# Causal select moved to GpSimd in the first layer, three loads for its attention weights, and new orders

### Which function is being tuned?

```python
def layernorm(x): return (x - x.mean(-1)) / sqrt(x.var(-1) + 1e-5)

# x: 16 x 256 x 256; 16 heads of 16
def attn0(x):                       # attn1 is the same with a rotary embedding on q and k
    q, k, v = split(x @ W_qkv.T)
    p = softmax(causal(q @ k.T / 16))
    return (p @ v) @ W_proj.T
def ffn0(x):                        # weights are looked up: 16 values, one index per weight
    return (silu(x @ lut[gate_idx].T) * (x @ lut[up_idx].T)) @ lut[down_idx].T   # 688 wide
def ffn1(x):                        # 8 experts of 176, the best two of each token, and a shared one of 352
    p = softmax(x @ gate_w.T); comb = p where among its top 2, else 0
    y = sum_e comb[:, e] * ((silu(x @ w1[e].T) * (x @ w2[e].T)) @ w3[e].T)
    return y + (silu(x @ sw1.T) * (x @ sw2.T)) @ sw3.T

x = x + attn0(layernorm(x)) + ffn0(layernorm(x))
x = x + attn1(layernorm(x)) + ffn1(layernorm(x))
```

### What does the change do?

- The two mask products of every transposed score unit in layer 0 (STM) go; GpSimd's select runs in both layers, and PV waits for it in both.
- The attention weights of layer 0 come in as qk0 (512 KB) and v0 (256 KB) instead of qkv0 (768 KB), each with its own split, beside wo0, which is loaded later.
- The table of values (LUT) is the first DMA issued, then the indices of the first chunk, then both entries of x. Before it was x, the indices, the table.
- ScalarE runs one exponential on two elements before its first step.
- In layer 1 the remaining 48 rows of each expert are dealt out in three tiles of 16 rows from each of the eight experts; one copy of the routing weights then serves all three, and the products (CB) that expanded them go. The routing weights are spread in three DMAs.
- All five lists are new. PE's list has 11 WARM steps in both; the first ones stand elsewhere.

```diff
 ORDERS = {
     "sp": """
-        LOAD:qkv0 LOAD:wo0 STK:0:0 STK:0:1 STK:0:2 STK:0:3 LOAD:qkv1 NM:0:0 NM:0:1 STK:1:0 STK:1:1 STK:1:2 STK:1:3
+        LUT IDX:0 XL:0 XL:1 LOAD:qk0 MASKS IDENT IDX:1 LOAD:v0 IDX:2 IDX:3 LOAD:qkv1 STK:0:0 STK:0:1 STK:0:2 STK:0:3
+        NM:0:0 NM:0:1 STK:1:0 STK:1:1 LOAD:wo0 STK:1:2 NM:1:0 STK:1:3 NM:1:1 LOAD:dn1_3 LOAD:gu1_0 LOAD:gu1_1
...
     "pe": """
-        X:0 WARM:11 WARM:7 WARM:4 QK:0 WARM:0 X:1 WARM:3 V:0 MAX:0:0 MAX:0:1 MXM:0:0 WARM:13 WARM:5 MXM:0:1 MAX:0:2
+        X:0 QK:0 V:0 X:1 WARM:5 WARM:13 MAX:0:0 MXM:0:0 MAX:0:1 MXM:0:1 WARM:7 MAX:0:2 MXM:0:2 MAX:0:3 MXM:0:3 G:0:0
...
     "act": """
-        VALUE:0:0 VALUE:0:1 X:0 HI:qkv0 VALUE:0:2 VALUE:0:3 VALUE:0:4 VALUE:0:5 VALUE:0:6 VALUE:0:7 QK:0 VALUE:1:0
+        VALUE:0:0 VALUE:0:1 VALUE:0:2 VALUE:0:3 HI:qk0 VALUE:0:4 X:0 VALUE:0:5 VALUE:0:6 HI:v0 VALUE:0:7 VALUE:1:0
...
     "dve": """
-        LNS:0 BIT:0:0 DIFF BIT:0:1 LNN:0 BIT:0:2 BIT:0:3 SELECT:0:0 X:0 LO:qkv0 BIT:1:0 SELECT:0:1 LNS:1 SELECT:0:2
+        BIT:0:0 BIT:0:1 DIFF BIT:0:2 LNS:0 LNS:1 SELECT:0:0 LNN:0 SELECT:0:1 LO:qk0 X:0 BIT:0:3 SELECT:0:2 BIT:1:0
...
     "pool": """
-        LNS:0 LNS:1 WLO:0 WLO:1 WLO:2 H:0:0 H:0:1 H:0:2 H:0:3 H:1:0 H:1:1 WLO:3 H:1:2 H:1:3 LO:gu1_0 H:0:4 H:0:5
+        LNS:0 LNS:1 WLO:0 WLO:1 H:0:0 ST:0:0 ST:0:1 ST:0:2 ST:0:3 ST:0:4 ST:0:5 WLO:2 H:0:1 H:0:2 ST:0:6 ST:0:7
...
@@ sync
-            sp.dma_start(xt[:, 0, :, :], dram_batch(x_in, 0)).then_inc(x_loaded[0], 16)
-            load_indices(0)
-            sp.dma_start(lut[:, :], lut_in.partition_broadcast(P)).then_inc(table_loaded, 16)
-            sp.dma_start(ident[:, :], ident_in).then_inc(ident_loaded, 16)
...
+                elif kind == "LUT":
+                    sp.dma_start(lut[:, :], lut_in.partition_broadcast(P)).then_inc(table_loaded, 16)
...
@@ tensor
-                                           start=kb == 1, stop=r >= B, skip_group_check=True)
-                    if r >= B:
-                        mm.then_inc(unit_ready, 1)
-                elif kind == "STM":
-                    for r2 in range(2):
-                        diag = banks(("ST", r, j))[:, r2, P:3 * P].rearrange("p (a c) -> p a c", c=P)
-                        mm = pe.matmul(diag, identb[:, :], maskb[:, 1:2, :].broadcast_to([P, 2, P]), start=False,
-                                       stop=True, skip_group_check=True)
+                                           start=kb == 1, stop=True, skip_group_check=True)
                     mm.then_inc(unit_ready, 1)
                 elif kind == "PV":
...
-                    if r < B:
-                        unit_read(pe, ("ST", r, 2 * j))
-                        unit_read(pe, ("ST", r, 2 * j + 1))
-                    else:
-                        pe.wait_ge(masked, NPAIR * (r - B) + 2 * j + 2)
+                    pe.wait_ge(masked, NPAIR * r + 2 * j + 2)
...
@@ scalar
+            act.wait_ge(neg_half_set, 1)
+            act.activation(rsum[:, :], negh[:, :], ACT.Exp)
             for kind, r, j in ORDER["act"]:
...
```

More of the change, by code:

```diff
@@ L47 @@
 EREST = EI - P
+EPART = P // NE
 NF = (T0, TS + TE)
@@ L116 @@
[L116 to L125, removed]
@@ new lines @@
+        MXM:1:5 PV:0:3 G:1:1 D:0:2 ST:1:1 MAX:1:6 MXM:1:6 G:1:2 V:1 D:0:3 MAX:1:7 MXM:1:7 TR:0 PV:1:0 NM:1:1 G:1:3
+        ST:1:2 ST:1:3 D:1:0 G:0:4 ST:1:4 ST:1:5 D:1:1 D:1:2 G:0:5 OT:0 D:1:3 PV:1:1 ST:1:6 ST:1:7 PV:1:2 PROJ:0
+        D:0:4 PV:1:3 D:0:5 WARM:6 TR:1 G:1:4 OT:1 G:1:5 X:2 PROJ:1 QK:2 WARM:2 D:1:4 G:2:0 D:1:5 G:2:1 WARM:10
+        WARM:11 WARM:0 VR:2 G:2:2 G:2:3 CT:2 D:2:0 D:2:1 G:2:4 MAX:2:0 MAX:2:1 MXM:2:0 G:2:5 X:3 MXM:2:1 G:2:6
+        MAX:2:2 MXM:2:2 MAX:2:3 MXM:2:3 D:2:2 QK:3 NM:2:0 D:2:3 D:2:4 G:2:7 G:2:8 ST:2:0 MAX:2:4 MXM:2:4 D:2:5 D:2:6
@@ new lines @@
+        ST:2:1 MAX:2:5 MXM:2:5 G:2:9 ST:2:2 MAX:2:6 MXM:2:6 G:2:10 PV:2:0 ST:2:3 MAX:2:7 MXM:2:7 G:2:11 D:2:7 NM:2:1
+        PV:2:1 MAX:3:0 MAX:3:1 MXM:3:0 MXM:3:1 D:2:8 G:2:12 D:2:9 ST:2:4 ST:2:5 G:2:13 G:3:0 MAX:3:2 ST:2:6 MXM:3:2
+        D:2:10 D:2:11 ST:2:7 MAX:3:3 MXM:3:3 PV:2:2 MAX:3:4 MXM:3:4 NM:3:0 PV:2:3 G:3:1 VR:3 G:3:2 D:2:12 D:2:13
+        MAX:3:5 CT:3 MXM:3:5 G:3:3 ST:3:0 MAX:3:6 MXM:3:6 D:3:0 D:3:1 MAX:3:7 ST:3:1 MXM:3:7 G:3:4 TR:2 NM:3:1
+        PV:3:0 ST:3:2 ST:3:3 G:3:5 G:3:6 D:3:2 ST:3:4 ST:3:5 PV:3:1 D:3:3 G:3:7 D:3:4 G:3:8 ST:3:6 ST:3:7 PV:3:2
@@ new lines @@
+        VALUE:3:2 VALUE:3:3 G:0:2 VALUE:3:4 NM:1:0 H:0:2 G:0:3 VALUE:3:5 ST:0:7 VALUE:3:6 G:1:0 H:0:3 VALUE:3:7
+        ST:1:0 ST:1:1 PV:0:3 V:1 G:1:1 H:1:0 WHI:3 PV:1:0 G:1:2 NM:1:1 H:1:1 ST:1:2 G:1:3 ST:1:3 H:1:2 HI:wo0 H:1:3
+        G:0:4 ST:1:4 ST:1:5 H:0:4 HI:gu1_0 OT:0 G:0:5 PV:1:1 ST:1:6 ST:1:7 HI:dn1_0 H:0:5 PV:1:2 HI:dn1_3 HI:dn1_1
+        PV:1:3 G:1:4 OT:1 HI:gu1_1 X:2 H:1:4 G:1:5 HI:dn1_4 H:1:5 G:2:0 G:2:1 H:2:0 ROTHI:2 H:2:1 VR:2 HI:gu1_4 LT:2
+        HI:gu1_2 HI:gu1_6 G:2:2 CT:2 G:2:3 HI:dn1_2 H:2:2 HI:gu1_3 G:2:4 X:3 G:2:5 H:2:3 H:2:4 G:2:6 NM:2:0 H:2:5
@@ new lines @@
+        H:2:6 HI:gu1_5 ST:2:0 G:2:7 G:2:8 ST:2:1 ROTHI:3 G:2:9 H:2:7 ST:2:2 G:2:10 H:2:8 PV:2:0 ST:2:3 H:2:9 NM:2:1
+        G:2:11 G:2:12 H:2:10 HI:dn1_5 PV:2:1 ST:2:4 G:2:13 H:2:11 ST:2:5 G:3:0 H:2:12 ST:2:6 ST:2:7 H:2:13 HI:dn1_6
+        PV:2:2 PV:2:3 H:3:0 G:3:1 NM:3:0 VR:3 LT:3 CT:3 H:3:1 G:3:2 ST:3:0 H:3:2 G:3:3 ST:3:1 NM:3:1 G:3:4 ST:3:2
+        HI:wo1 ST:3:3 PV:3:0 H:3:3 G:3:5 G:3:6 H:3:4 PV:3:1 ST:3:4 ST:3:5 H:3:5 G:3:7 H:3:6 G:3:8 H:3:7 ST:3:6
+        ST:3:7 H:3:8 G:3:9 PV:3:2 G:3:10 OT:2 PV:3:3 H:3:9 H:3:10 G:3:11 G:3:12 OT:3 H:3:11 G:3:13 H:3:12 H:3:13
@@ new lines @@
+        SELECT:1:1 SELECT:1:2 SELECT:1:3 X:1 MAX:0:0 MAX:0:1 SELECT:1:4 MAX:0:2 MAX:0:3 SELECT:1:5 SELECT:1:6
+        MAX:0:4 BIT:2:1 MAX:0:5 MAX:0:6 SELECT:2:0 SELECT:2:1 MAX:0:7 G:0:0 QK:1 SELECT:2:2 BIT:2:2 BIT:2:3
+        SELECT:2:3 BIT:3:0 SELECT:2:4 SELECT:2:5 SELECT:2:6 BIT:3:1 MAX:1:0 BIT:3:2 BIT:3:3 G:0:1 MAX:1:1 MAX:1:2
+        MAX:1:3 SELECT:3:0 G:0:2 SELECT:3:1 G:0:3 MAX:1:4 SELECT:3:2 G:1:0 MAX:1:5 SELECT:3:3 SELECT:3:4 MAX:1:6
+        SELECT:3:5 SELECT:3:6 MAX:1:7 G:1:1 YP:0 TR:0 G:1:2 G:1:3 G:0:4 LO:wo0 OT:0 G:0:5 YP:1 YA:0 LO:qkv1 YF:0
@@ new lines @@
+        LNS:2 TR:1 LNN:2 OT:1 G:1:4 X:2 G:1:5 QK:2 ROT:2 G:2:0 YF:1 YA:1 G:2:1 LNS:3 ROTLO:2 LT:2 G:2:2 G:2:3 LNN:3
+        MAX:2:0 G:2:4 MAX:2:1 X:3 MAX:2:2 MAX:2:3 H:2:3 G:2:5 H:2:4 G:2:6 H:2:5 H:2:6 QK:3 ROT:3 MAX:2:4 G:2:7 G:2:8
+        MAX:2:5 ROTLO:3 H:2:7 MAX:2:6 G:2:9 MAX:2:7 H:2:8 G:2:10 H:2:9 G:2:11 MAX:3:0 MAX:3:1 H:2:10 G:2:12 H:2:11
+        G:2:13 H:2:12 MAX:3:2 MAX:3:3 H:2:13 MAX:3:4 G:3:0 LT:3 G:3:1 MAX:3:5 YF:2 G:3:2 MAX:3:6 G:3:3 MAX:3:7 TR:2
+        G:3:4 H:3:3 G:3:5 H:3:4 G:3:6 H:3:5 H:3:6 G:3:7 G:3:8 H:3:7 H:3:8 G:3:9 OT:2 G:3:10 TR:3 YA:2 H:3:9 G:3:11
@@ L172 @@
+        LO:dn1_2 LO:gu1_4 G:2:3 G:2:4 G:2:5 G:2:6 LO:gu1_5 ROT:3 G:2:7 ST:2:0 ST:2:1 G:2:8 ST:2:2 LO:dn1_4 G:2:9
+        ST:2:3 LO:gu1_6 G:2:10 G:2:11 LO:dn1_5 G:2:12 ST:2:4 ST:2:5 ST:2:6 G:2:13 ST:2:7 H:3:0 LO:dn1_6 H:3:1 ST:3:0
+        H:3:2 ST:3:1 G:3:3 ST:3:2 G:3:4 ST:3:3 G:3:5 G:3:6 ST:3:4 ST:3:5 LO:wo1 G:3:7 ST:3:6 ST:3:7 G:3:8 G:3:9
+        G:3:10 G:3:11 G:3:12 G:3:13
     """,
@@ L205 @@
 ADDS = {r: [s for s in ORDER["dve"] if s[0] in ("YA", "YP", "YF") and s[1] == r] for r in range(R)}
+PV_BEFORE = {s: sum(t[0] == "PV" for t in ORDER["pe"][:i]) for i, s in enumerate(ORDER["pe"]) if s[0] == "WARM"}
 SUM_NTH = {step(t): n for n, t in enumerate(SUMS)}
@@ L340, in build @@
         comb = sb("comb", [P, BLK, 40])
-        with nc.sbuf_tensor("comb_raw", [64 + NE, S], F32) as comb_raw:
-            comb_rows = comb_raw[64:64 + NE, :]
-        combT = sb("combT", [40, S], F32R)
+        comb_rows = sb("comb_rows", [NE, S])
         pair = [ctx.enter_context(nc.psum_tensor(f"pair{n}", [P, 2, 512], F32)) for n in "ab"]
@@ L368, in build @@
         masks_loaded, const_loaded, ones_set = sem("masks_loaded"), sem("const_loaded"), sem("ones_set")
-        esel_loaded, comb_cleared = sem("esel_loaded"), sem("comb_cleared")
-        comb_rows_done, comb_in_dram, comb_spread = sem("comb_rows_done"), sem("comb_in_dram"), sem("comb_spread")
+        comb_cleared = sem("comb_cleared")
+        comb_in_dram, comb_spread = sem("comb_in_dram"), [sem(f"comb_spread{n}") for n in range(3)]
         idx_loaded = [sem(f"idx_loaded{n}") for n in range(N_CHUNKS)]
@@ L525, in _ @@
                     sp.dma_start(raw_piece(r), dram[:, col:col + width]).then_inc(piece_loaded[r], 16)
-                    if r == "wo0":
-                        load_rest()
+                elif kind == "XL":
+                    sp.dma_start(xt[:, r, :, :], dram_batch(x_in, r)).then_inc(x_loaded[r], 16)
+                elif kind == "IDX":
+                    sp.dma_start(idx_of(r), idx0[:, 0, IDX_AT[r]:IDX_AT[r] + WIDTH[r]]).then_inc(idx_loaded[r], 16)
+                elif kind == "LUT":
+                    sp.dma_start(lut[:, :], lut_in.partition_broadcast(P)).then_inc(table_loaded, 16)
+                elif kind == "IDENT":
```

(55 more changed lines are left out.)

134 lines of the change are left out of this document (38 added, 96 removed).

### Where does the old version spend its time?

One profiled execution on the slowest core, in us unless ns is written; L12 is line 12 of the kernel. 1 busy time (PEld: TensorE's weight loads), 2 busy tenths in 40 slices (PEclk: granted clock), 3 DMA queues, 4 the chain that ended last, 5 costly groups with the idle time before them and its releaser, 6 DMA issues.

```text
span 219.2 us, 4589 instructions; the slowest of 8 cores (216.0 to 219.2 us)
## 1 busy us (share of the span) xinstructions
PE 191.8 (87%) x1706; PEld 164.8 (75%) x1706; DVE 159.5 (73%) x314; ACT 131.1 (60%) x224; POOL 95.2 (43%) x97
## 2 busy tenths in 40 slices
PE   0376399998999999989998999899999999999993
PEld 0366387685588977779997778778869988889993
DVE  2389998999999998367599654986387674544663
ACT  0699981988998857856637512537623635654040
POOL 5104014310441337363964995674981144343220
PEclk9999757999999999999999999999999999999999
DMA  4860456602653001999503576002653005000001
GB/s 107 245 217 0 67 95 104 171 4 38 106 88 62 4 0 13 252 263 320 168 21 54 91 240 142 7 3 43 103 95 56 3 2 194 2 0 3 28 20 48
DMA packets 10276, 19.05 MB, mean 87 GB/s; under 512 B 2560, under 2 KB 3984, under 8 KB 10000
## 3 DMA queue, kind: packets, MB, share of 16 engines
q1 hardware_dynamic: 10176, 18.68, 35.9%
q0 software_dynamic: 80, 0.10, 0.2%
HBM read 11.87 MB, written 0.54 MB: 57 GB/s over the span
## 4 chain that ended last, share of the span: by engine, by line
PE 51%; DVE 18%; issue 4%; ACT 2%; SPq 2%; DMA 1%; POOL 1%; DVEq 0%
PE gu L565 5%; PE gu L566 5%; PE gu L567 5%; PE acc L565 4%; DVE values L879 4%; PE pv L681 4%; PE acc L567 3%; PE acc L566 3%; DVE mx L984 3%; PE pairb L655 3%; PE paira L655 2%; PE paira L627 2%; SPq L502 2%; DVE mx L983 2%; PE pv L684 1%
## 5 line engine op out<-in xcount | busy, mean ns | idle before, releaser
L879 DVE COPY_PREDICATED values<-bits,values 128x1024 f32<-128x1024 uint16 (+1 forms) x28 | 38.0, 1387 | 1.5 <-ACT values L776 1.0
L565 PE MATMUL gu<-xT,wG 128*128 128x256 f32 x112 | 32.6, 291 | 0.1
L566 PE MATMUL gu<-xT,wG 128*128 128x256 f32 x112 | 31.6, 282 | 0.0
L567 PE MATMUL gu<-xT,wG 128*128 128x256 f32 x112 | 31.5, 281 | 0.0
L1059 POOL TENSOR_TENSOR hs<-hb,hs 128x256 fp32r<-128x256 f32 (+1 forms) x18 | 16.2, 903 | 30.4 <-ACT hs L855 30.3
L855 ACT CAST hs<-hb 128x256 fp32r<-128x256 f32 (+1 forms) x40 | 16.1, 406 | 19.5 <-POOL hb L1089 9.5
L1089 POOL TENSOR_TENSOR hb<-hb,combB 128x256 f32<-128x256 f32 x22 | 16.5, 754 | 23.2 <-DVE hb L1022 22.3
L1027 DVE TENSOR_TENSOR hs<-hb,hs 128x256 fp32r<-128x256 f32 x22 | 11.5, 528 | 18.2 <-ACT hs L855 18.2
L1015 DVE SCALAR_TENSOR_TENSOR th<-th,gu 128x256 f32<-128x256 f32 (+1 forms) x40 | 16.5, 413 | 10.4 <-ACT th L846 10.2
L776 ACT ACTIVATE values<-bits,lut,lutd 128x1024 f32<-128x1024 uint16 x16 | 18.7, 1231 | 7.1 <-DVE bits L871 5.4
L565 PEld LDWEIGHTS gu<-xT,wG 128*128 128x128 f32 x112 | 21.1, 188 | 1.2 <-DVE hb L1022 0.6
(11 more groups left out here) (192 smaller groups left out, 579.3 us busy)
## 6 DMA issues: line engine op xcount, KB each, us to landing
stk<-split SPq DMA_DIRECT2D x96, 64.0 KB, 2.4
rawG<-w_lin SPq DMA_DIRECT2D x7, 512.0 KB, 11.4
rawA<-w_lin SPq DMA_DIRECT2D x8, 256.0 KB, 5.1
combB<-comb_kept SPq DMA_DIRECT2D x2, 1024.0 KB, 6.6
rawQ<-w_lin SPq DMA_DIRECT2D x1, 776.0 KB, 4.5
idx<-idx SPq DMA_DIRECT2D x3, 256.0 KB, 7.0
rawB<-w_lin SPq DMA_DIRECT2D x1, 768.0 KB, 8.7
xt<-x_in SPq DMA_DIRECT2D x2, 256.0 KB, 5.0
```

The lines of the kernel that those rows point to most:

```text
L565: pe.matmul(out, lhs(0), rhs(0), start=start, stop=False, **more)
L566: pe.matmul(out, lhs(0), rhs(1), start=False, stop=False, **more)
L567: return pe.matmul(out, lhs(1), rhs(0), start=False, stop=stop, **more)
L879: dve.copy_predicated(value_of(r, kept), bit_of(r, bit), value_of(r, other)).then_inc(select_done, 1)
```

### What were the times without the change?

| | |
|---|---|
| time, median of 3 | 221.26 us |
| profiled execution: its time | 221.16 us |
| its span on the slowest core | 219.2 us (the eight cores: 216.0 to 219.2) |
| TensorE products (PE) | 191.8 us busy, 87% |
| VectorE (DVE) | 159.5 us, 73% |
| ScalarE (ACT) | 131.1 us, 60% |
| GpSimd (POOL) | 95.2 us, 43% |
| TensorE idle, waiting for the first normalized rows (L711) | 14.9 us |

### What happened to the run time?

New time over old: 1.0167, so slower.

The changed kernel takes 224.8 us (median; 224.55 to 225.84) where the kernel before takes 221.22 us: the ratio is 1.0167, 95% interval 1.0132 to 1.0202. The profiled execution took 224.92 us, with a span of 223.2 us on the slowest core and 219.9 us on the fastest.

What follows compares the result with a forecast made beforehand. In layer 0 VectorE was taken as the limit until the last select, then TensorE. Gains of 2 us (earlier start), 2 us (mask products) and 1 us (layer 1) took 221.3 to 216.3, called 216 us, range 211 to 221.

Steps and rivals of the forecast that it cites:

- it has the room: Layer 0: GpSimd, busy 5.03 of 20 us from 60 to 80 us, can take 16 selects of 0.65 us, with some waits showing.
- the table first: 2 us: Start of layer 0: table of values issued first, ScalarE and VectorE's selects begin some 2.5 us earlier; 2 us counted.
- the mask products: 2 us: Layer 0, second entry, 80 to 92 us: dropping its mask products frees about 3 us of full TensorE; 2 should stay.
- layer 1 and its lists: 1 us: Layer 1: its smaller products and its lists together save 1 us.
- The other side: Layer 0: PV waits for GpSimd's selects, eight times 0.65 us, earlier start lost to late x; about 223 us; slower: chance 0.15.

### Why was the prediction wrong?

It forecast 216 us, in a range of 211 to 221; the kernel takes 224.8 us, where 221.2 was the time before.

The main cause is the one part that the prediction counted as a gain: moving the causal mask of layer 0 from TensorE to GpSimd. Made alone in the kernel before, with only GpSimd's list rearranged for it, it costs 4.3 us (225.58 against 221.24 us). Taken out of the changed kernel, with the two mask products of each unit put back, it gives back 1.8 us of the slowest core (222.98 us) and 2.7 us of the mean core (221.1 to 218.4 us).

- **The step that failed: "it has the room".** GpSimd was busy 5.03 of 20 us, and from that the prediction took it that 16 selects of 0.65 us would fit, at the price of some waits. But the engine that sets this stretch, from VectorE's second split of q and k to the last table select, is VectorE, full with predicated copies and index bits, and the stretch went from 30.95 to 34.75 us. VectorE and GpSimd hold each other up. Six selects took 7.85 us and three copies beside them 5.01 us, instead of 4.29 us with the mask on TensorE; one index bit step of 0.48 us took 2.2 us beside a GpSimd split. The 28 copies went from 38.0 to 39.7 us, 14 bit steps from 5.7 to 7.6 us. With the selects cut to two columns, which leaves most of the mask out but keeps all steps and waits, the copies went back to 38.1 us and the mean core to 218.5 us: what holds the copies up is the data that the selects move, not the handing over. The slowest core still took 224.49 us, as on five cores a bit step met the GpSimd split of a chunk. That split was there before the change, and without any mask a bit step met it too, on three cores. The Trainium skill, "SBUF — State Buffer", section "SBUF: two separate sides", states that VectorE and GpSimd share a pair of ports, as an exclusive lock held for a whole instruction, against VectorE instructions that use both ports, or that have two SBUF inputs while the GpSimd instruction reads SBUF. The traces agree: a copy of 1.3 us that met a GpSimd split of 2.54 us took 3.48 us and ended 1.16 us after it, a copy beside a select ended 1.16 us after that select, and the blocked bit step ended 0.34 us after its split.

- **What came with the move: TensorE's clock.** The move also took 32 mask products from TensorE. On the profiled core it then waited 1.33 us, up to 57.1 us, for the DMA that stacks rows; with the products put back it waited 0.36 us for the same rows. Its granted clock was 0.50, that is 1.2 GHz, from about 59 to 69 us, it waited another 1.06 us for VectorE's row maxima, and VectorE in turn waited for it. The blocked bit step began at 60.1 us, so it did not start this. Wherever the selects were on GpSimd and the products gone, the clock fell in this stretch on all eight cores. With the selects kept and the products put back beside them it held on seven of eight, and the stretch was 31.25 us, against 30.75 us with the products alone, although the copies still took 39.4 to 39.8 us there. So the longer copies by themselves cost the stretch some 0.5 us there (1.8 us where two bit steps were moved as well, 32.5 us); the rest of the 4 us that the move costs the changed kernel's stretch came with the slow clock and the blocked bit step. How it divides between these two stays open: moving two bit steps ahead of the GpSimd split freed 1.8 us of VectorE and gained nothing (225.43 us), since waits for the slow TensorE took its place. The missing products alone do not do it either: without any mask the clock fell on five cores of eight, yet the stretch was 30.55 us and the kernel took 222.2 us. Nor does the stretch explain everything, for with selects and products together the kernel still took 226.0 us and the mean core 220.5 us; where that time lies is not shown.

- **The step "the table first: 2 us" failed as well.** The prediction read the wait on one core. There the table of values landed at 8.0 us and was waited for; on the other seven cores of the same execution it landed between 6.3 and 7.3 us, and what ended last was ScalarE's load of its activation table, 1.28 us, behind the first index bits. As medians of eight cores ScalarE began its linear functions at 6.6 us instead of 7.6, the first table select started at 9.7 us instead of 10.0, and the second split of q and k at 47.8 us instead of 48.0. With the first three loads back in their old order ScalarE began at 6.8 us, so little of that one microsecond is the table's place. Most of it was lost again at the first table select, which on seven of eight cores came 3.3 to 3.4 us after the indices: VectorE's new list has index bits and the statistics of both entries ahead of it. The kernel with the old order of those loads took 224.44 us, no difference that can be told; the order is not the cause of the loss either.

- **The step "the mask products: 2 us" was mis-sized.** The prediction counted 16 products and some 3 us from 80 to 92 us, where TensorE was full. In the trace ten ran there and kept TensorE busy for 1.59 us: within a unit they start 0.11 to 0.12 us apart, though each is 0.28 us long. Without selects, the kernel with the products took 222.98 us and the one without any mask 222.2 us: 0.8 us of time, 0.7 us of the mean core. Beside the kernel before, measured with each, the two cannot be told apart (ratios 1.0069 and 1.006). Without the products the way from the last table select to the first rotary product was 1.6 us shorter (31.0 to 29.4 us), but the way from there to the second was 1.4 us longer (28.6 to 30.0 us).

- **The step "layer 1 and its lists: 1 us" came to nothing in sum.** From the second rotary product to the end the changed kernel is 3.1 us shorter (82.5 to 79.35 us), more than was counted, but it is 2.15 us longer from the last table select to the first rotary product and 1.1 us longer between the two. With the old mask the rest of the change still costs 1.7 us (222.98 against 221.24 us), and from the last table select to the first rotary product it takes 31.0 us instead of 27.4. One piece is seen: a core on which a copy met a GpSimd split spans 222.6 us, the others at most 219.8 us. The rest was not taken apart. With ScalarE's split of the first layer 1 weights, which stands in this part, moved back, the kernel took 226.9 us, since GpSimd's list then held two selects behind it.

- **The other side was named with the wrong path.** The prediction's way to a slower kernel was PV waiting for the selects, for 223 us. In the changed kernel such waits come to 0.4 us on the profiled core. Where only the selects were moved, PV did wait, 3.2 us in two places. The late x, which that way also named, did come, at 6.5 us instead of 3.9, but the second split of q and k was not later for it.

### What carries over to other kernels?

An idle engine has room only if what it is given does not take something from the engine that sets the time: before work goes to GpSimd, look at whether VectorE runs such instructions as the predicated copies and bit steps here in that very stretch, and compare durations of the same instruction with and without a neighbour. When products are taken from TensorE, look at whether it then idles there and what its granted clock does. Before a wait on a load is given a price, read it on every core, and when a new order takes it away, look for what then comes last. On eight cores, an instruction that is blocked or not by chance of phase spreads the cores, and the slowest one is the time, so read all cores before a mean is believed.

### What did the runs show that was not expected?

- A two-column select is no quick step beside VectorE either: 16 of them took 8.9 us on the profiled core, from 198 ns for the shortest to 2381 ns for one that was held up.
- The same kernel on the same chip runs the stretch in 31.4 us on one core and 35.4 us on another of one execution, although the program is the same; the short one had its TensorE clock low for about 3 us only there, and no blocked bit step.
- TensorE had 1668 products instead of 1706 (32 of them are the mask), and its busy time fell by 3.8 us (191.8 to 188.0 us), while the kernel became longer by 3.6 us.
